# Two attention layers: the loops over batches written out as straight code on all five engines

## The chip, the cores and the metric

The kernel runs on one core of one Trainium2 chip. Its time is the device time in microseconds (us) of one execution. The kernel before takes 3730.19 us, the median of three runs (3727.57 to 3732.10). The core has five engines with an instruction stream each: TensorE (PE, matmuls; PEld are its weight loads), VectorE (DVE), ScalarE (ACT), GpSimd (POOL) and SyncE (SP, which here only issues DMAs). They meet through semaphores alone.

## The reference

`x` is 16 batches of 256 rows of 128. Four blocks follow each other, each added to `x` under a tanh gate: cross-attention with 16 heads of 8 over 1601 keys, a ternary feed-forward, a second cross-attention with an integer mask, and a top-2 mixture of 8 experts. Only the two attentions are touched.

```python
x = x + jnp.tanh(g_xattn[0]) * _L0_xattn_ref(_layernorm(x), ctx, ctx, mask, Wq, bq, Wk, bk, Wv, bv, Wo, bo)
x = x + jnp.tanh(g_ffn[0]) * _L0_ffn_ref(_layernorm(x), W_fc, ln_w, ln_b, W_proj)
x = x + jnp.tanh(g_xattn[1]) * _L1_xattn_ref(ctx, ctx, _layernorm(x), mask, Wq, Wk, Wv, Wo, bo)
x = x + jnp.tanh(g_ffn[1]) * _L1_ffn_ref(_layernorm(x), router_w, w1, w3, w2)
# in an attention, per batch and head
scores = q @ k.T                      # 256 x 1601, depth 8
attn = softmax(where(mask, scores, fill) / sqrt(8))
out = attn @ v                        # then all heads @ Wo.T + bo
```

## The kernel before

`attention(nc, layer, ...)` is called twice and works through the 16 batches in a software pipeline. The body of batch `b` (each engine has its own: `pe_body`, `act_body`, `dve_body`, `pool_body`, `sp_body`) holds five kinds of work, each switched by a flag: `exp` (scores, exponentials and products with the values of batch b), `mx_on` (the maxima of the rows of scores of batch b+1), `prep` (keys and queries of batch b+2), `vals` (values, and in layer 1 the transposed mask, of batch b+1), `epi` (output projection of batch b-1). What belongs to even and odd batches lies in two halves of each buffer, chosen by `par`, which is `b % 2`.

On TensorE a batch is 52 steps (`tau`), 4 groups of head pairs by 13 tiles of 128 keys. A step writes two score banks (line 355; in layer 1 ahead of it the mask, lines 344 and 346, which for the short last tile is line 339), puts in the row-maximum matmuls of the next batch where the table `ROWMAX` says (line 386), and multiplies the exponentials of two steps ago with the values (line 367). Three score banks rotate: ScalarE takes a bank, writes its exponentials (line 528) and counts `evac`, for which TensorE waits before it writes the bank again (`slot`, line 327). At the top of a batch it also waits for the row maxima of that batch, placed into `qx` by a DMA (`max_in`, lines 396 and 397), and in layer 1 for the crossed mask (`mbias_crossed`, lines 402 and 403); lines 397 and 403 are how these two waits appear in the trace. VectorE reduces the row maxima (lines 628 and 633) out of two banks of their own. The last VectorE instruction of a batch is line 655; the stretches "by batch" below run from one start of it to the next.

The 16 batches are: two fill-in bodies (-2 and -1), batches 0 to 13 in the steady form, and three bodies to run out (14, 15, 16). The steady ones are a hardware loop, `Fori`, of 7 turns with two bodies in each, even then odd, on TensorE and ScalarE (`whole_by_slots`, line 829) and on VectorE and GpSimd (`whole_by_batch`, line 839). So a jump back stands ahead of batches 2, 4, 6, 8, 10 and 12. On SyncE (`whole_of_loads`, line 849) batch 0 stands alone, the loop has 6 turns over an odd and then an even batch, and its jumps stand ahead of batches 3, 5, 7, 9 and 11. Within a turn the two bodies are straight code. Addresses that depend on the batch (`bass.ds(...)` with the loop's register) are worked out by the engine at run time: in `dve_body` on line 646, in `pool_body` for `x`, in `sp_body` for the DMAs. The other loops of the kernel, in `ternary_ffn` (line 1047) and `expert_ffn` (line 1181), have the same form.

Of the kernel before, what the change touches and what calls it, by code (L numbers as in the profile page):

```python
# [7 lines left out]
B, S, D = 16, 256, 128  # L8
# [37 lines left out]
NSB = 3  # L46
# [72 lines left out]
def attention(nc, layer, x, stats, ident, ident_bf, d, scratch, kept):  # L119

    first = layer == 0
    with ExitStack() as ctx:
# [602 lines left out]
        def sp_body(par, exp, mx_on, prep, vals, epi, b, more, late):  # L725
# [86 lines left out]
            if exp:  # L812
# [7 lines left out]
        steady = dict(exp=1, mx_on=1, prep=1, vals=1, epi=1)  # L820
        after = [(B - 2, dict(exp=1, mx_on=1, prep=0, vals=1, epi=1)),
                 (B - 1, dict(exp=1, mx_on=0, prep=0, vals=0, epi=1)),
                 (B, dict(exp=0, mx_on=0, prep=0, vals=0, epi=1))]

        def whole_by_slots(eng, body):
            s0 = 0
            for b, flags in before:
                s0 = (s0 + body(b % 2, s0=s0, **flags)) % NSB
            with eng.Fori(0, (B - 2) // 2) as i:
                for par in range(2):  # L830
                    n = body(par, s0=s0, **steady)
                    assert n % NSB == 0
            for b, flags in after:
                s0 = (s0 + body(b % 2, s0=s0, **flags)) % NSB

        def whole_by_batch(eng, body):
            for b, flags in before:
                body(b % 2, b=b, **flags)
            with eng.Fori(0, (B - 2) // 2) as i:
                for par in range(2):  # L840
                    body(par, b=i * 2 + par, **steady)
            for b, flags in after:
                body(b % 2, b=b, **flags)

        def whole_of_loads(eng, body):
            for b, flags in before:
                body(b % 2, b=b, more=1, late=0, **flags)
            body(0, b=0, more=1, late=0, **steady)
            with eng.Fori(0, (B - 4) // 2) as i:
                for k in (1, 2):  # L850
                    body(k % 2, b=i * 2 + k, more=1, late=1, **steady)
            for b, flags in [(B - 3, steady)] + after:
                body(b % 2, b=b, more=0, late=int(b < B - 1), **flags)

        with nc.Block() as block:
            @block.tensor
            def _(eng):
                nonlocal pe
                pe = eng
                pe.sem_inc(evac, NSB)  # L860
                pe.sem_inc(rm_free, 2)
                whole_by_slots(eng, pe_body)

            @block.scalar
            def _(eng):
                nonlocal act
                act = eng
                act.sem_inc(pv_done, LAG)
                act.sem_inc(step_free, 1)
                whole_by_slots(eng, act_body)  # L870

            @block.vector
            def _(eng):
                nonlocal dve
                dve = eng
                whole_by_batch(eng, dve_body)

            @block.gpsimd
            def _(eng):
                nonlocal pool  # L880
                pool = eng
                pool.sem_inc(mbias_free, 2)
                whole_by_batch(eng, pool_body)

            @block.sync
            def _(eng):
                nonlocal sp
                sp = eng
                sp.sem_inc(parts_free, 1)
                sp.sem_inc(mask_used, 1)  # L890
                whole_of_loads(eng, sp_body)
                sp.drain()
# [588 lines left out]
```

## Time and profile before

| what | value |
|---|---|
| median of the runs | 3730.19 us |
| the profiled execution's own time | 3698.14 us, of which 3696.3 us span |
| TensorE matmul busy | 3360.3 us, 91% |
| VectorE, ScalarE, GpSimd busy | 2352.5, 2276.8, 753.3 us |
| mean granted TensorE clock | 0.934 of full |
| layer 0 steady batches | from about 162 to 1280 us |
| layer 1 steady batches | from about 1678 to 3122 us |

[...] A row of the timeline gives start, length, engine, line, operation, what it writes and reads, how many, and in brackets how long the engine stood idle before and what the profile holds to have ended that. "PEq" there is TensorE's own sequencer, "issue" is time in which nothing that the profile shows was waited for. Matmuls are pipelined, so their busy time includes time in which two overlap.

### The profile page before, as it was taken

To read this page: it belongs to the slowest core of one execution; us is meant where nothing else is said; L and a number is where in the kernel's file an instruction comes from. 1 tells how busy PE (TensorE), PEld (TensorE's weight loads), DVE (VectorE), ACT (ScalarE), POOL (GpSimd) and SP (SyncE) were. 2 spreads that over 40 slices of the span, in tenths; PEclk is the share of its full clock that TensorE was granted. 3 is DMA by queue.
4 is the path that set the end of the run, shared out by engine and by line. 5 is a ranking of instruction groups with operands and counts; after the bars stand their busy time and mean duration, and the time that the engine had idled before them with its cause. 6 is when DMAs were issued, how large, how long until landed. Compare 5 with 4: busy or idle time off the path is not lost. (4 is left out here: it accounts for less than half of the span.)

```text
span 3696.3 us, 82020 instructions
## 1 busy us (share of the span) xinstructions
PE 3360.3 (91%) x31648; PEld 1396.6 (38%) x31648; DVE 2352.5 (64%) x4267; ACT 2276.8 (62%) x4426; POOL 753.3 (20%) x675
## 2 busy tenths in 40 slices
PE   1999999999999997669999999998999999969999
PEld 0233333333333333413333333333333333325665
DVE  2787878778787854456656665665656666515555
ACT  0187878878787885415666666666656666752222
POOL 3231212222211201242212222222212222000000
PEclk7599999999999998858999999999989999989999
DMA  5334433334433210173333234444333233110000
GB/s 103 68 64 85 81 75 65 64 70 97 76 78 65 51 18 7 43 116 79 73 70 79 52 77 85 86 86 86 73 66 80 49 78 76 26 36 4 6 6 9
DMA packets 90101, 231.78 MB, mean 63 GB/s; under 512 B 16169, under 2 KB 50393, under 8 KB 83578
## 3 DMA queue, kind: packets, MB, share of 16 engines
q1 hardware_dynamic: 86650, 213.86, 29.4%
q10 hardware_dynamic: 3072, 12.59, 1.5%
q8 instruction: 272, 4.46, 0.5%
q14 instruction: 107, 0.88, 0.1%
HBM read 158.56 MB, written 54.92 MB: 58 GB/s over the span
## 5 line engine op out<-in xcount | busy, mean ns | idle before, releaser
L528 ACT ACTIVATE probs<-a_scores 128x512 f32<-128x512 f32 (+1 forms) x3328 | 1800.8, 597 | 519.7 <-PE a_scores L355 468.1
L633 DVE CUSTOM_DVE_ANT_1 a_masked<-a_rowmax,a_mbias 128x802 bf16<-128x802 f32 x1024 | 996.0, 992 | 629.8 <-PE a_rowmax L386 628.7
L628 DVE TENSOR_REDUCE a_mx<-a_rowmax 128x1 f32<-128x802 f32 x1024 | 985.8, 989 | 303.4 <-PE a_rowmax L386 291.9
L386 PE MATMUL a_rowmax<-kx,qx 49*128 49x401 bf16 x4096 | 1018.6, 352 | 103.3 <-PEq L379 76.2
L367 PE MATMUL a_pv<-probs,vx 128*9 128x256 f32 (+1 forms) x13344 | 1054.0, 388 | 0.6 <-issue 0.2
L355 PE MATMUL a_scores<-qx,kx 52*128 52x256 bf16 (+1 forms) x6656 | 1021.2, 276 | 31.4 <-PEq L397 17.9
L355 PEld LDWEIGHTS a_scores<-qx,kx 52*128 52x128 bf16 (+1 forms) x6656 | 392.6, 97 | 695.8 <-ACT probs L528 290.1
L344 PE MATMUL a_scores<-a_mbiasT,ident_bf 64*64 64x512 bf16 x1536 | 316.9, 402 | 61.9 <-ACT probs L528 41.8
L367 PEld LDWEIGHTS a_pv<-probs,vx 128*9 128x9 f32 (+1 forms) x13344 | 198.5, 88 | 456.6 <-issue 335.0
L386 PEld LDWEIGHTS a_rowmax<-kx,qx 49*128 49x128 bf16 x4096 | 288.9, 96 | 208.8 <-issue 93.4
L664 POOL CAST a_nparts<-a_nm 128x16 bf16<-128x16 f32 x64 | 12.7, 198 | 1562.0 <-POOLq L675 1022.9
L346 PE MATMUL a_scores<-a_mbiasX,ident_bf 64*64 64x512 bf16 x1536 | 317.2, 406 | 0.0
L1276 ACT ACTIVATE f_sg<-f_pg 128x512 f32<-128x512 f32 x128 | 76.3, 597 | 244.7 <-PE f_pg L1235 244.7
L344 PEld LDWEIGHTS a_scores<-a_mbiasT,ident_bf 64*64 64x64 bf16 x1536 | 90.8, 103 | 341.6 <-ACT probs L528 296.3
L479 PE MATMUL a_scores<-a_ctxT,a_wk 128*128 128x400 f32 (+1 forms) x256 | 144.0, 652 | 47.7 <-PEq L477 47.7
L720 POOL TENSOR_SCALAR a_mbias<-a_mask_in 128x1601 bf16<-128x1601 int32 x32 | 180.2, 5632 | 2.4
L1348 DVE TENSOR_TENSOR f_hT<-f_pu,f_sg 128x512 f32<-128x512 f32 x128 | 88.5, 691 | 94.2 <-PE f_pu L1237 90.4
L1235 PE MATMUL f_pg<-f_xnT,f_w 128*128 128x512 f32 x256 | 135.7, 612 | 13.7 <-PEq L1252 11.4
L592 ACT COPY vx<-a_scores 128x512 f32<-128x512 f32 (+1 forms) x128 | 64.7, 505 | 123.9 <-PE a_scores L486 123.9
L486 PE MATMUL a_scores<-a_wv,a_ctxT 128*128 128x128 f32 (+1 forms) x832 | 133.8, 303 | 0.0
L1246 PEld LDWEIGHTS f_po<-f_w,f_hT 128*128 128x128 f32 x1024 | 123.1, 192 | 26.8 <-issue 26.8
L1237 PE MATMUL f_pu<-f_xnT,f_w 128*128 128x512 f32 x256 | 133.0, 602 | 0.0
(139 smaller groups left out, 2285.4 us busy)
## 6 DMA issues: line engine op xcount, KB each, us to landing
key_parts<-a_kparts SPq DMA_DIRECT2D x64, 600.4 KB, 8.8
kx<-key_parts SPq DMA_DIRECT2D x128, 300.2 KB
a_ctxT<-in_ctxT SPq DMA_DIRECT2D x32, 800.5 KB, 4.5
kx<-key_parts SPq DMA_DIRECT2D x128, 200.1 KB
a_mask_in<-in_mask SPq DMA_DIRECT2D x16, 1601.0 KB, 17.1
kx<-key_parts SPq DMA_DIRECT2D x128, 100.1 KB
qx<-query_parts SPq DMA_DIRECT2D x128, 96.0 KB
a_mbiasX<-a_mbiasT ACTq DMA_DIRECT2D x32, 384.0 KB, 5.5
```

The source lines that it names most:

```text
L344: nc.tensor.matmul(scores[bank_a][rows, :], ident_bf[rows, rows], mbiasT[rows, par, t:t + 1, :].broadcast_to([64, 2, S]), start=True, stop ...
L346: nc.tensor.matmul(scores[bank_b][across, :], ident_bf[rows, rows], mbiasX[rows, par, t:t + 1, :].broadcast_to([64, 2, S]), start=True, st ...
L355: mm = nc.tensor.matmul(scores[bank][0:w, pp * S:(pp + 1) * S], kx[at:at + ROWS, par, p, t * P:t * P + w], qx[at:at + ROWS, par, p, :], st ...
L367: mm = nc.tensor.matmul(pv[at:at + DH + 1, 0:S], vx[0:w, of, t, 2 * (2 * g + pp) + j, :], probs[0:w, (2 * tau + j) % NPB, pp * S:(pp + 1) ...
L386: mm = nc.tensor.matmul(rowmax[k % 2][:, 512 * c:512 * c + RMW], qx[at:at + MAX_ROW, nxt, p, qt * P:(qt + 1) * P], kx[at:at + MAX_ROW, nxt ...
L479: nc.tensor.matmul(scores[bank][:, 0:KW[i]], wk[:, :], ctxT[:, par, KO[i]:KO[i] + KW[i]], start=True, stop=True).then_inc(filled, 1)
L486: mm = nc.tensor.matmul(scores[bank][0:w, (t - a) * D:(t - a + 1) * D], ctxT[:, nxt, t * P:t * P + w], wv[:, :], start=True, stop=True)
L528: nc.scalar.activation(probs[0:w, u % NPB, :], scores[bank][0:w, :], ACT.Exp, scale=SCALE)\
L628: nc.vector.tensor_reduce(mx[:, qt, j, p, half:half + 1], src, AX.XY, ALU.max)\
L633: nc.vector.tensor_tensor_reduce(masked[:, k % 2], src, over, 1.0, LOWEST, ALU.add, ALU.max, mx[:, qt, j, p, half:half + 1]).then_inc(rm_f ...
L720: ins = nc.gpsimd.tensor_scalar(mbias[:, par, qt, :], mask_in[:, qt, :], 0.0, MASKED, ALU.is_equal, ALU.mult)
L1235: nc.tensor.matmul(pg[k % 2][:, :], w1[:, e, c * P:(c + 1) * P], xnT[:, par, :], start=True, stop=True).then_inc(gates_ready, 1)
```

## The change

The three helpers that order the bodies no longer open a loop: batches 0 to 13 are written out with their number as a constant, with the same flags, the same `par`, and the same conditions for SyncE's loads. No body is touched; the order within each engine's stream stays as it was executed before.

```diff
--- before.py
+++ after.py
@@ -826,31 +826,20 @@
             s0 = 0
             for b, flags in before:
                 s0 = (s0 + body(b % 2, s0=s0, **flags)) % NSB
-            with eng.Fori(0, (B - 2) // 2) as i:
-                for par in range(2):
-                    n = body(par, s0=s0, **steady)
-                    assert n % NSB == 0
-            for b, flags in after:
+            for b, flags in [(b, steady) for b in range(B - 2)] + after:
                 s0 = (s0 + body(b % 2, s0=s0, **flags)) % NSB
 
         def whole_by_batch(eng, body):
             for b, flags in before:
                 body(b % 2, b=b, **flags)
-            with eng.Fori(0, (B - 2) // 2) as i:
-                for par in range(2):
-                    body(par, b=i * 2 + par, **steady)
-            for b, flags in after:
+            for b, flags in [(b, steady) for b in range(B - 2)] + after:
                 body(b % 2, b=b, **flags)
 
         def whole_of_loads(eng, body):
             for b, flags in before:
                 body(b % 2, b=b, more=1, late=0, **flags)
-            body(0, b=0, more=1, late=0, **steady)
-            with eng.Fori(0, (B - 4) // 2) as i:
-                for k in (1, 2):
-                    body(k % 2, b=i * 2 + k, more=1, late=1, **steady)
-            for b, flags in [(B - 3, steady)] + after:
-                body(b % 2, b=b, more=0, late=int(b < B - 1), **flags)
+            for b, flags in [(b, steady) for b in range(B - 2)] + after:
+                body(b % 2, b=b, more=int(b + 3 < B), late=int(0 < b < B - 1), **flags)
 
         with nc.Block() as block:
             @block.tensor
```

First place: TensorE at the end of the first loop body pair of layer 0 (the difference between the two programs; `kx`, `qx` are keys and queries, `probs` the exponentials, `vx` the values).

```order
 L355 MATMUL a_scores<-qx,kx 65x256 x2
 L367 MATMUL a_pv<-probs,vx 9x256 x4
-L829 REGISTER_ALU
-L829 COMPARE_AND_BRANCH
+L355 MATMUL a_scores<-qx,kx 128x256 x2
+L386 MATMUL a_rowmax<-kx,qx 128x401 x2
+L355 MATMUL a_scores<-qx,kx 128x256 x2
+L386 MATMUL a_rowmax<-kx,qx 128x401 x2
+L367 MATMUL a_pv<-probs,vx 9x256 x4
+L355 MATMUL a_scores<-qx,kx 128x256 x4
```

The register count and the conditional jump are gone, and the next batch's matmuls stand there in their place; the same happens at each of the 7 turns. In the whole program TensorE's rows grow from 2583 to 10185.

Second place: ScalarE in layer 1, at the start and in the middle of the steady batches, before.

```order
L604 DMA a_mbiasX<-a_mbiasT 64x3072
L605 DMA a_mbiasX<-a_mbiasT 64x3072
L829 UNCONDITIONAL_BRANCH
L528 ACT_TABLE_LOAD
L528 ACTIVATE probs<-a_scores 128x512 x3
L533 COPY outT<-a_pv 128x256
...
L528 ACTIVATE probs<-a_scores 128x512 x21
L528 ACTIVATE probs<-a_scores 65x512 x2
L829 REGISTER_ALU
L829 COMPARE_AND_BRANCH
```

And with the change, at the same two places.

```order
L604 DMA a_mbiasX<-a_mbiasT 64x3072
L605 DMA a_mbiasX<-a_mbiasT 64x3072
L528 ACT_TABLE_LOAD
L528 ACTIVATE probs<-a_scores 128x512 x3
L533 COPY outT<-a_pv 128x256
...
L528 ACTIVATE probs<-a_scores 128x512 x21
L528 ACTIVATE probs<-a_scores 65x512 x2
L528 ACTIVATE probs<-a_scores 128x512 x3
L533 COPY outT<-a_pv 128x256
```

The load of the function table for `Exp` stood inside the loop, at its top, and so in each of the 7 turns; in the straight code it stands once, ahead of batch 0.

## Rows read from the trace of the kernel before

**Rows 1.** Head of the page, and the two queues that fetch instructions: packets, MB, share.
```profile
span 3696.3 us, 82020 instructions
...
q8 instruction: 272, 4.46, 0.5%
q14 instruction: 107, 0.88, 0.1%
```

**Rows 2.** Busy time by stretch, layer 0: batches 2, 3, 4, 6, 8, 10, 12.
```profile
core 0: us, PE busy (x) PEld busy (x) DVE busy (x) ACT busy (x) POOL busy (x), PEclk, DMA share, GB/s
321.21:406.35 85.14, 82.21 (x814) 30.69 (x816) 63.20 (x70) 64.17 (x124) 17.81 (x19) 0.92 0.36 70
406.35:482.35 76.00, 75.41 (x805) 28.74 (x803) 63.07 (x70) 63.55 (x124) 17.80 (x19) 1.00 0.41 78
482.35:565.95 83.60, 80.56 (x814) 30.39 (x816) 63.20 (x70) 63.85 (x124) 17.80 (x19) 0.94 0.37 71
641.95:723.92 81.97, 79.20 (x814) 30.00 (x816) 63.20 (x71) 63.75 (x124) 17.80 (x19) 0.96 0.37 73
799.91:883.35 83.44, 80.54 (x814) 30.36 (x816) 63.20 (x70) 63.85 (x124) 17.80 (x19) 0.94 0.36 72
959.34:1041.33 81.99, 79.19 (x814) 29.99 (x816) 63.20 (x70) 63.75 (x124) 17.81 (x19) 0.96 0.39 73
1117.33:1203.73 86.40, 83.59 (x814) 31.25 (x816) 63.20 (x71) 64.17 (x124) 17.80 (x19) 0.90 0.36 69
```

**Rows 3.** The same, layer 1: batches 2, 3, 4, 6, 8, 10, 12.
```profile
1877.40:1988.00 110.60, 101.57 (x1040) 39.91 (x1042) 64.38 (x135) 69.29 (x131) 25.80 (x20) 0.94 0.35 72
1988.00:2085.75 97.75, 94.96 (x1030) 38.04 (x1029) 64.18 (x135) 67.85 (x130) 25.79 (x20) 1.00 0.40 81
2085.75:2192.98 107.23, 100.15 (x1040) 39.08 (x1042) 64.38 (x135) 69.30 (x131) 25.81 (x20) 0.95 0.36 74
2290.73:2398.88 108.15, 101.21 (x1040) 39.23 (x1042) 64.37 (x134) 69.29 (x131) 25.80 (x20) 0.94 0.35 74
2497.83:2609.30 111.47, 101.76 (x1040) 39.91 (x1042) 64.37 (x135) 69.30 (x131) 25.80 (x20) 0.94 0.35 71
2707.04:2820.17 113.13, 104.41 (x1040) 40.41 (x1042) 64.37 (x135) 69.31 (x131) 25.79 (x20) 0.91 0.35 70
2917.92:3024.71 106.79, 100.17 (x1040) 38.99 (x1042) 64.38 (x135) 69.29 (x131) 25.80 (x20) 0.95 0.37 75
```

**Rows 4.** Waits: engine, line, released by: us in total, times, longest.
```profile
PE a_scores L355 <- PEq L397: 17.9, 6, 3.2
...
PE a_scores L344 <- PEq L403: 15.9, 6, 2.8
...
PE a_scores L355 <- issue: 9.8, 6, 2.9
```

**Rows 5.** TensorE in order of time around the first jump back of layer 0.
```profile
start us, us, engine line op out<-in xcount [idle before <-releaser]
320.24 0.62 PE L367 MATMUL a_pv<-probs,vx 128*9 128x256 f32 x8
323.89 0.38 PE L355 MATMUL a_scores<-qx,kx 52*128 52x256 bf16 x2 [3.03 <-PEq L397]
324.04 0.66 PE L386 MATMUL a_rowmax<-kx,qx 49*128 49x401 bf16 x4
324.38 0.61 PE L355 MATMUL a_scores<-qx,kx 52*128 52x256 bf16 x2
```

**Rows 6.** Stretches behind that jump and at a stall inside batch 2, layer 1.
```profile
323.80:337.00 13.20, 13.11 (x70) 4.12 (x72) 5.38 (x7) 6.51 (x13) 0.00 (x0) 0.52 0.01 3
1923.80:1926.50 2.70, 0.09 (x4) 0.09 (x1) 0.00 (x0) 0.37 (x1) 0.00 (x0) 1.00 0.85 163
```

**Rows 7.** TensorE weight loads behind the first and last jump of layer 1.
```profile
1882.65 0.13 PEld L386 LDWEIGHTS a_rowmax<-kx,qx 49*128 49x128 bf16 x2 [2.09 <-DVE a_mx L633]
...
2923.39 0.13 PEld L386 LDWEIGHTS a_rowmax<-kx,qx 49*128 49x128 bf16 x2 [2.39 <-issue]
```

**Rows 8.** ScalarE at the first jump of layer 1; its table loads on L528.
```profile
1879.46 1.28 ACT L528 ACT_TABLE_LOAD   x1 [2.19 <-issue]
...
L528 ACT ACT_TABLE_LOAD  x7: 1283/1283/1283, 1659.6 to 2919.9; - x7
```

**Rows 9.** VectorE queue on L646: address arithmetic in the loops.
```profile
L646 DVEq FUSED_REGOPS  x112: 65/93/105, 163.3 to 3025.9; - x112
```

**Rows 10.** ScalarE at the first batch of layer 0.
```profile
161.76 0.60 ACT L528 ACTIVATE probs<-a_scores 128x512 f32<-128x512 f32 x1 [24.02 <-PE a_scores L355]
```

## The prediction

> **What bounds the kernel now.** I read first the busy times by stretch, one stretch for each batch, then the waits of TensorE, then the order of time around the places where it stood still.
>
> An odd batch of layer 0 takes 76.0 us at a granted clock of 1.00, with TensorE busy 75.4, ScalarE 63.6 and VectorE 63.1 (batch 3, the second stretch in [rows 2]); an odd batch of layer 1 takes 97.75 us at 1.00, with TensorE busy 95.0 (batch 3 again, the second stretch in [rows 3]). So at its full pace each layer is bound by TensorE's stream and by the three banks that pass between it and ScalarE. The even batches do the same work: within 1.5 us ScalarE, VectorE and GpSimd are busy as long. Yet they take 82.0 to 86.4 us in layer 0 and 106.8 to 113.1 in layer 1, at clocks of 0.90 to 0.96. The reader is to see that the gap comes and goes with parity, and that parity here is the same as "a jump back stands ahead of it".
>
> The waits say where it begins. TensorE stood before its first score matmul of a batch 6 times in layer 0, 17.9 us in all, and 6 times before its first mask matmul in layer 1, 15.9 us [rows 4]. Six is the number of jumps back in a layer. [...]
>
> **The change part by part.**
>
> *The jumps and loop counts go on each engine*: on TensorE 12 taken jumps back, and the entries and exits of two loops. I price the taken ones by the whole excess of an even batch over an odd one, since that holds the stall, the slow clock and all that follows. Layer 0: the six even batches are 85.14, 83.60, 81.97, 83.44, 81.99 and 86.40, together 502.5; six times 76.0 is 456.0; excess 46.5 us [rows 2]. Layer 1: 110.60, 107.23, 108.15, 111.47, 113.13 and 106.79, together 657.4; six times 97.75 is 586.5; excess 70.9 us [rows 3]. Sum 117.4 us.
>
> What it is made of, as a cross-check. In layer 0 17.9 us are the stalls [rows 4], which leaves 28.6, or 4.8 a jump, for the slow stretch. By the clock, 13.2 us at 0.52 lose 13.2 x 0.48 = 6.3 us behind the first jump, and that batch's excess without its stall is 9.1 - 3.0 = 6.1 us [rows 2, 5, 6]. It closes. In layer 1 the jump stalls are 15.9 [rows 4]. A second stall of 2.1 to 2.4 us (it is 2.09 at the first of the six jumps, 2.39 at the last, up to 2.64 between) follows some 3 us later, before the second row-maximum weights [rows 7]; six of it, at their mean of about 2.3, are 14 us. The rest, 41 us, is slow clock and the stalls of the next paragraph.
>
> *Stalls inside a batch.* Of the 9.8 us that TensorE lost to nothing visible before score matmuls [rows 4], the one at 1926.5 us (2.63 us) stands in batch 2 of layer 1, while the DMA engines are 0.85 busy and no compute engine works [rows 6]; batches 8 and 10 have one of up to 2.9 at the same instruction. These three batches are longer than the other three by (110.60 + 111.47 + 113.13) - (107.23 + 108.15 + 106.79) = 13.0 us, 4.3 each [rows 3]. I take them for blocks of instructions that come late while the DMA queues are full. That isn't tied to the jump for certain, and straight code fetches as much: the two queues moved 5.34 MB for 82020 executed instructions, 65 bytes each [rows 1], while the program itself, with its loops, is far smaller. So each turn of a loop was already fetched anew, and the change adds no fetching. All three may vanish (they occur only in batches that follow a jump) or all may stay; bounds 0 and 13.0 us. I leave one, 4.3 us, since none of the 14 odd batches and no batch of layer 0 has one.
>
> [...]
>
> *ScalarE's table loads in layer 1 go from 7 to 1*: 6 x 1.283 = 7.7 us of ScalarE [rows 8]. At nothing of their own: the load at 1879.46 us comes while TensorE itself has just begun to fill a bank (its stall ended at 1879.8), and ends at 1880.74, when the first banks are full. If that cover goes with the stall the load is gone too, so nothing is late in its place. It is part of the 70.9 already.
>
> *VectorE's address arithmetic*: 112 x 93 ns = 10.4 us over both layers [rows 9], hidden behind VectorE's waits for row maxima (busy 63 of 76 and 64 of 97.75 us a batch). Price nothing; were VectorE the bound it would be 10 us to the good. GpSimd (18 and 26 us busy a batch) and SyncE lose the same few instructions. Every DMA is issued in the same place of SyncE's queue. SyncE's own jumps stood ahead of odd batches from batch 3 on, and batch 3 of either layer runs with TensorE idle for 0.6 and 2.8 us in all [rows 2, 3], so they were hidden.
>
> *Entries.* Before batch 0 of layer 0 ScalarE is idle 24.02 us for scores [rows 10]: TensorE waits there for the row maxima, whose chain the change leaves alone. Nothing saved, nothing lost. What comes late when the stalls are gone? The odd batches answer: they run without a stall behind batches that had one. Shortening the even ones by 6 to 15 us takes that much slack from loads issued a batch ahead; no odd batch waits for a load now although its own loads have no more time than the new even ones will. Zero, with the late block above as the reserve.
>
> Sum: 117.4 - 4.3 = 113.1 us. Against the profiled execution, 3698.1 - 113.1 = 3585.0. The median of the runs is 32 us above the profiled one, for a reason that the profile can't show; I take the gain as it is: 3730.2 - 113.1 = 3617.1.
>
> **Rivals.**
> *Late blocks spread (B).* Straight code passes block borders at shifting places of a batch, so more of them may fall into the full DMA queues of layer 1. For: three stalls at one fixed place, in six chances. Against: 14 odd batches without one. With one in every second of the 14 steady batches of layer 1 it is 7 x 4.3 = 30 us: 3643.
> *The clock dips for reasons of its own (C).* Only the stalls go: 17.9 + 15.9 + 14 = 47.8, hence 3682. Against: every dip of the steady batches begins at a stall, and odd batches hold 1.00 for 76 and 98 us. For: no stretch of the profile shows 1.00 for a thousand microseconds, as would be asked now.
> *The jump isn't the cause (D).* What TensorE waits for at the top of a batch is also the placed maxima and, in layer 1, the mask. If these are late in even batches only, the change does nothing: 3730. Against: the same waits stand at the top of odd batches, which show no idle time; and VectorE, GpSimd and SyncE do nothing that depends on parity. [...]
> *Slower (E).* [...] The change turns into a loss from 117.4 / 4.3 = 27 late blocks on, of the 272 that the first queue fetched [rows 1]; with two in each of the 28 steady batches it is 56 x 4.3 = 241, so 3730 - 117 + 241 = 3854. Against: 3 late now, and the fetched amount doesn't grow.
> *More than forecast (F).* If part of the 32 us between the profiled execution and the median are longer jump stalls, say half, 3601.
>
> **How the numbers follow.** Forecast 0.64, B 0.14, F 0.07, C 0.06, D 0.04, E 0.05. The forecast's own range, with none or all three of the stalls left, is 3613 to 3626. The range for 8 in 10 takes in F, the forecast and most of B: 3599 to 3652. About 0.2% (7 us) is what a measurement can tell from no change. Faster by more than that: forecast, B, F, C, 0.91; within: most of D, 0.03; slower: E and a remnant, 0.06.
>
> **What would show it.** In the profile after: no idle time over 2 us on TensorE at the top of a batch; granted clock 1.00 in batches 1 to 14 of both layers and a mean above 0.95 for the whole; even batches at 76 and 98 us; one table load on ScalarE in the second attention; the first instruction queue at no more than 272 packets. Clock dips without stalls would prove C, stalls of 2 to 3 us amid the batches B or E, stalls at unchanged places D. The forecast is wrong if even batches don't come down to within 2 us of the odd ones.

## The result, and the profile after

| | median us | lowest to highest | runs |
|---|---|---|---|
| before | 3728.88 | 3706.74 to 3732.1 | 4 |
| after | 3619.89 | 3593.29 to 3643.42 | 4 |

After is 0.9735 of before (95% interval 0.9697 to 0.9773), 109 us less by the medians and 99 by the ratio. The forecast was 3617.1 in a range of 3599 to 3652. The profiled execution of after, the fastest of its four, has a span of 3591.5 us, 104.8 less than the 3696.3 of before; its own time is 3593.29 us, where 3585.0 was forecast.

The head of the page of after, with its clock row, and the two queues that fetch instructions (packets, MB, share); they answer to [rows 1]:

```profile
span 3591.5 us, 81516 instructions
...
PE 3300.7 (92%) x31648; PEld 1384.4 (39%) x31648; DVE 2351.4 (65%) x4267; ACT 2266.2 (63%) x4420; POOL 753.7 (21%) x675
...
PEclk7599999999999998858999999999999999989999
...
q8 instruction: 245, 4.01, 0.5%
q14 instruction: 121, 0.99, 0.1%
```

Straight code needed fewer fetched blocks on the first queue (245 for 272) and a few more on the second; together 5.00 MB for 5.34. TensorE is busy for 92% of a shorter span.

The busy time by batch shows where the 104.8 us came from. Batches 2 and 3 of layer 0, then 3, 4, 9 and 12 of layer 1; columns as in [rows 2, 3]:

```profile
320.71:396.72 76.01, 75.77 (x811) 29.02 (x811) 63.10 (x71) 63.55 (x124) 17.81 (x19) 1.00 0.40 78
396.72:472.71 75.99, 75.75 (x811) 29.02 (x811) 63.09 (x70) 63.55 (x124) 17.80 (x19) 1.00 0.41 78
...
1927.33:2029.03 101.70, 96.94 (x1036) 39.16 (x1037) 64.20 (x135) 67.94 (x130) 25.80 (x20) 0.98 0.39 78
2029.03:2126.78 97.75, 95.34 (x1036) 38.24 (x1037) 64.57 (x134) 67.84 (x130) 25.80 (x20) 1.00 0.40 81
2518.49:2620.14 101.65, 97.44 (x1036) 39.17 (x1038) 64.20 (x134) 67.85 (x130) 25.80 (x20) 0.98 0.39 78
2816.84:2919.84 103.00, 98.54 (x1036) 39.26 (x1038) 64.19 (x135) 68.06 (x130) 25.80 (x20) 0.97 0.36 77
```

Every batch from 1 to 13 of layer 0 now takes 75.99 to 76.01 us, so the whole 46.5 us of [rows 2] are gone, and 2.1 us more in batches 0 (1.6) and 13 (0.6). In layer 1 the steady batches 1 to 13 take 97.75 to 98.94, but for 3, 9 and 12. The excess over 97.75 in batches 2 to 13 is 15.9 us, of which these three hold 13.1; before it was 70.9 in the even batches [rows 3] and 1.2 in batch 7. That is 56.2 us less in batches 2 to 13. In sum 46.5 + 2.1 + 56.2 = 104.8; the other parts of the program differ by at most 1.4 us each, in both directions, and cancel.

What stands in the three batches, TensorE in order of time (start, duration, engine, line, idle before and its releaser):

```profile
1970.36 2.03 PE L486 MATMUL a_scores<-a_wv,a_ctxT 128*128 128x128 f32 x8 [2.33 <-issue]
...
2559.42 0.59 PE L367 MATMUL a_pv<-probs,vx 128*9 128x256 f32 x2 [1.78 <-issue]
...
2857.13 0.27 PE L355 MATMUL a_scores<-qx,kx 52*128 52x256 bf16 x1 [2.04 <-issue]
```

and the stretches at the first of them:

```profile
1966.00:1970.40 4.40, 2.07 (x27) 0.58 (x19) 1.97 (x4) 1.79 (x4) 0.00 (x0) 1.00 0.93 298
1970.40:1974.00 3.60, 3.60 (x18) 2.26 (x18) 0.21 (x1) 1.05 (x2) 0.00 (x0) 0.53 1.01 364
1974.00:1980.00 6.00, 6.00 (x73) 2.40 (x72) 4.47 (x9) 4.24 (x9) 0.00 (x0) 1.00 0.13 50
```

They look like the stalls inside the batch before [rows 6]: nothing in the trace that TensorE waits for, DMA engines full (0.93), then some microseconds at a clock of 0.53 of full. But they stand in other batches, at three different lines. No idle time of TensorE over 1 us is left at the tops of the batches.

### The profile page after: what moved, and what is told of

Same layout as the page of the kernel before. It is cut to its first block and busy times, and to the rows that moved or that the text cites. A ratio compares the mean times of both kernels' runs of the same rounds, so it can differ in the third digit from the quotient of the medians.

```text
span 3591.5 us, 81516 instructions
## 1 busy us (share of the span) xinstructions
PE 3300.7 (92%) x31648; PEld 1384.4 (39%) x31648; DVE 2351.4 (65%) x4267; ACT 2266.2 (63%) x4420; POOL 753.7 (21%) x675
## 3 DMA queue, kind: packets, MB, share of 16 engines
q8 instruction: 245, 4.01, 0.5%
## 5 line engine op out<-in xcount | busy, mean ns | idle before, releaser
L528 ACT ACTIVATE probs<-a_scores 128x512 f32<-128x512 f32 (+1 forms) x3328 | 1798.9, 597 | 469.6 <-PE a_scores L355 418.0
L386 PE MATMUL a_rowmax<-kx,qx 49*128 49x401 bf16 x4096 | 1003.5, 348 | 93.2 <-PEq L379 76.4
L367 PE MATMUL a_pv<-probs,vx 128*9 128x256 f32 (+1 forms) x13344 | 1037.6, 383 | 2.5 <-issue 2.0
L355 PE MATMUL a_scores<-qx,kx 52*128 52x256 bf16 (+1 forms) x6656 | 1008.8, 274 | 5.8 <-issue 2.0
L367 PEld LDWEIGHTS a_pv<-probs,vx 128*9 128x9 f32 (+1 forms) x13344 | 198.1, 88 | 448.6 <-issue 325.6
L344 PE MATMUL a_scores<-a_mbiasT,ident_bf 64*64 64x512 bf16 x1536 | 313.9, 398 | 47.0 <-ACT probs L528 43.2
L344 PEld LDWEIGHTS a_scores<-a_mbiasT,ident_bf 64*64 64x64 bf16 x1536 | 90.4, 103 | 321.1 <-ACT probs L528 302.7
L479 PE MATMUL a_scores<-a_ctxT,a_wk 128*128 128x400 f32 (+1 forms) x256 | 131.4, 601 | 47.5 <-PEq L477 47.5
```

Of the source, the lines that this page charges most:

```text
L344: nc.tensor.matmul(scores[bank_a][rows, :], ident_bf[rows, rows], mbiasT[rows, par, t:t + 1, :].broadcast_to([64, 2, S]), start=True, stop ...
L355: mm = nc.tensor.matmul(scores[bank][0:w, pp * S:(pp + 1) * S], kx[at:at + ROWS, par, p, t * P:t * P + w], qx[at:at + ROWS, par, p, :], st ...
L367: mm = nc.tensor.matmul(pv[at:at + DH + 1, 0:S], vx[0:w, of, t, 2 * (2 * g + pp) + j, :], probs[0:w, (2 * tau + j) % NPB, pp * S:(pp + 1) ...
L386: mm = nc.tensor.matmul(rowmax[k % 2][:, 512 * c:512 * c + RMW], qx[at:at + MAX_ROW, nxt, p, qt * P:(qt + 1) * P], kx[at:at + MAX_ROW, nxt ...
L528: nc.scalar.activation(probs[0:w, u % NPB, :], scores[bank][0:w, :], ACT.Exp, scale=SCALE)\
```

## Experiment 1: which engine's jump is it?

**TensorE alone straight (e1).** The kernel before with

```diff
         def whole_by_slots(eng, body):
 ...
+            if eng is pe:
+                for b in range(B - 2):
+                    n = body(b % 2, s0=s0, **steady)
+                    assert n % NSB == 0
+                for b, flags in after:
+                    s0 = (s0 + body(b % 2, s0=s0, **flags)) % NSB
+                return
             with eng.Fori(0, (B - 2) // 2) as i:
```

> Only TensorE's batches are written out; the other four engines keep their loops. Theory A (the price of a jump is TensorE's own; the other engines' jumps are covered): even batches of layer 0 at 76.0 us and of layer 1 at 97.8 us, profiled span near 3590, gain about 105 us. Theory B (every engine's jump has a price, and it shows once TensorE no longer stalls at the same moment): ScalarE is idle about 2.2 us at each of its 12 jumps and loads a table of 1.28 us at six, TensorE runs out of score banks after about 0.5 us, so even batches are 2 to 6 us longer than odd ones, and the gain is about 60 to 80 us.

Measured: 3659.79 us (3650.4 to 3672.25), ratio 0.9855 (0.9818 to 0.9891): by the medians 62 us of the change's 109, by the ratios 54 of 99. The 3 us at the tops are gone, but in layer 0 the even batches are still 77.4 to 82.1 us and in layer 1 102.8 to 110.6. Not all of the latter is at the tops: stalls inside batches are here too, and the odd batches 3, 9 and 11 are together 16.2 us over 97.75. TensorE and then ScalarE at the jump ahead of batch 2 of layer 1, in the trace of e1:

```profile
1847.77 0.62 PE L367 MATMUL a_pv<-probs,vx 128*9 128x256 f32 x8
1851.08 0.37 PE L344 MATMUL a_scores<-a_mbiasT,ident_bf 64*64 64x512 bf16 x1 [2.69 <-ACT probs L528]
...
1845.98 1.08 ACT L528 ACTIVATE probs<-a_scores 65x512 f32<-65x512 f32 x2 [0.70 <-PE a_scores L355]
1849.04 1.28 ACT L528 ACT_TABLE_LOAD   x1 [1.99 <-PE a_pv L367]
1850.34 1.08 ACT L528 ACTIVATE probs<-a_scores 128x512 f32<-128x512 f32 x2
```

ScalarE stands still 1.99 us, loads its table for 1.28 us and only then begins; TensorE has filled its banks and waits 2.69 us for the first exponential. The value matmuls that the row names as the releaser ended at 1848.39, 0.65 us before the load began; that the idle time is ScalarE's own jump is an inference here, and g3 below confirms it. So there is a second price, of 2 us against TensorE's 3, which stood in the shadow of TensorE's. In layer 0, which has no table load at that place, the same wait is 1.44 us:

```profile
321.51 0.28 PE L355 MATMUL a_scores<-qx,kx 52*128 52x256 bf16 x1 [1.44 <-ACT probs L528]
```

**All but TensorE straight (e2).** The edit is the mirror image: the loop is kept for `eng is pe`, and the other engines get the straight code of the change.

> TensorE keeps its loop, the other four engines are straight. Theory A and B both: TensorE's 12 stalls of 2.5 to 3.2 us and the slow clock behind them stay, excess of even batches about 46 us in layer 0 and 60 to 71 us in layer 1, span 3680 to 3700, gain 0 to 10 us (six table loads of 1.28 us gone). Rival (the stalls come from ScalarE's or VectorE's jumps): gain 100 us and no stall at the top of TensorE's even batches.

Measured: 3716.41 us (3711.11 to 3731.81), ratio 0.9993 (0.9975 to 1.0011). No gain; each jump of TensorE keeps its stall, as here ahead of batch 2 of layer 0:

```profile
326.97 0.38 PE L355 MATMUL a_scores<-qx,kx 52*128 52x256 bf16 x2 [3.32 <-PEq L397]
```

Taken by parts and by the medians, TensorE's share is worth 62 us, that of the others 5.5, which is not told apart from nothing, and both together 109. They don't add, since the jumps lie side by side and the longest decides.

**TensorE and ScalarE straight (g2).** As e1, with `if eng is pe or eng is act:`.

> The kernel before with TensorE's and ScalarE's programs straight and the loops of VectorE, GpSimd and SyncE kept. e1 (TensorE alone) kept even batches 1.4 to 6 us long in layer 0 and 5 to 13 in layer 1, with TensorE waiting for the probabilities of ScalarE. Theory: ScalarE's own jump and its table load are what is left; then this kernel runs as the changed one, 3600 to 3645, ratio 0.968 to 0.980, even batches of layer 0 at 76 us. Rival: the jump of VectorE (or of GpSimd) is as late and stands behind ScalarE's; then the even batches stay above 77 us and the time stays with e1, 3645 to 3665.

Measured: 3609.52 us (3599.41 to 3636.53), ratio 0.9721 (0.9691 to 0.9751). That is the changed kernel's gain within both intervals. The loops of VectorE, GpSimd and SyncE cost almost nothing: batch 2 of layer 0 in g2,

```profile
320.03:396.54 76.51, 75.91 (x811) 29.01 (x811) 63.11 (x70) 63.55 (x124) 17.80 (x19) 1.00 0.38 77
```

is 0.5 us over 76.00, and the other five even ones 0.4 each, 2.7 us in layer 0. Behind that jump TensorE's weight loads wait once 0.63 us for VectorE's maxima, a wait that after doesn't have there. So two of five engines hold nearly all of it.

## Experiment 2: what is a jump's price made of?

**A loop whose head is announced (e3, g3).** All loops are kept; with `hint_back_edge` TensorE has one instruction more, a note of the jump to come, at the top of each turn of the two attention loops. The trace of e3 records it on L829 as BRANCH_PREFETCH_HINT, 14 times, 31 ns each by the median:

```diff
-            with eng.Fori(0, (B - 2) // 2) as i:
+            with nc.Fori(0, (B - 2) // 2, engines=[eng.engine], hint_back_edge=eng is pe) as i:
```

> [...]
> The kernel before, all loops kept, with the announcement of the loop's head on TensorE and on ScalarE (e3 had it on TensorE alone: 3666, even batches of layer 0 77.4 to 77.6 us). If what ScalarE loses at its jump is the late block of the loop's head, it goes too, and the even batches of layer 0 fall to 76.0 to 76.6 us, with 3635 to 3650 in all. If it is the table load of 1.28 us that stands behind the jump, the even batches stay at 77.4 and the time at 3655 to 3670.

With the note on ScalarE too (`eng is pe or eng is act`): 3658.69 us (3650.39 to 3666.28), ratio 0.983 (0.98 to 0.9858). The even batches of layer 0 come to 76.56 to 77.12 us, and ScalarE's idle time ahead of its table loads is gone. The groups of these loads, first in e1 and then in g3 (busy, mean ns, idle before and what ended it):

```profile
L528 ACT ACT_TABLE_LOAD x7 | 9.0, 1283 | 13.6 <-PE a_pv L367 12.1 <-issue 1.5
```

```profile
L528 ACT ACT_TABLE_LOAD x7 | 9.0, 1283 | 1.8 <-issue 1.5
```

12.1 us at six jumps are 2.0 each; with the note they are 0. The loads remain, and layer 0, which has none, gained, so the first of the two theories holds: what ScalarE lost was the late block. By its total alone the run would have spoken for the second: 3658.69 lies in that one's 3655 to 3670, and 9 us above the 3635 to 3650 of the first, because of layer 1. The batches and the idle times decide. There the announced head is only the first block; TensorE stops at the next, whose packet starts at 1840.93 us, 1.1 behind the jump, and lands at 1842.15. Weight loads of g3 just behind the head of batch 2:

```profile
1841.34 0.10 PEld L355 LDWEIGHTS a_scores<-qx,kx 52*128 52x128 bf16 x1
1843.53 0.09 PEld L355 LDWEIGHTS a_scores<-qx,kx 52*128 52x128 bf16 x1 [2.10 <-issue]
```

That is the "second stall" of [rows 7], and it is there in g3 near the top of each even batch of layer 1 (1.8 to 2.4 us). In both traces the stall inside batch 2 follows it after 769 of TensorE's recorded instructions, which is 3 x 256 + 1. Layer 1's even batches stay at 105.5 to 114.7 us.

**An idle time without a jump (f4).** The changed kernel, where in the even batches of layer 0 TensorE first waits for two fills of a scratch tile by GpSimd:

```diff
+            if first and exp and mx_on and prep and par == 0:
+                pe.drain().then_inc(pause_asked, 1)
+                pe.wait_ge(pause_over, 1)
+                pe.sem_inc(pause_over, -1)
```

> The changed kernel, straight, with a pause and no jump: at the top of each even batch of layer 0 from batch 0 on TensorE drains and waits for two memsets on GpSimd of about 0.4 us each, which start once GpSimd has split the maxima (about 1.6 us behind the end of the batch); TensorE idle about 2.5 to 3 us. Theory P (the slow clock is the answer to the idle time, whoever makes it): clock 0.50 for 8 to 16 us behind each pause, even batches 81 to 86 us, 6 x 5 to 9 = 30 to 55 us in layer 0. Rival (the clock answers to what comes with a jump, such as an emptied queue or a fetch): clock stays at 1.00, even batches 78.5 to 79 us.

Measured: 3658.27 us (3651.97 to 3666.63), ratio 0.9837 (0.9785 to 0.9888). The two fills took 0.47 us each, the idle time came out at 3.38 us each, and the granted clock behind it falls as it does behind a jump (0.50 and 0.80 in the 12 us behind it here, 0.52 in the 13.2 us behind the first jump of before [rows 6]). TensorE's row (L403 is here the line that was L397, moved by the added ones), and the four stretches around and behind it:

```profile
329.79 0.38 PE L357 MATMUL a_scores<-qx,kx 52*128 52x256 bf16 x2 [3.38 <-PEq L403]
```

```profile
326.00:332.00 6.00, 2.62 (x26) 0.77 (x20) 2.18 (x4) 1.83 (x4) 1.72 (x6) 0.84 0.00 1
332.00:338.00 6.00, 6.00 (x35) 1.61 (x31) 3.07 (x5) 3.20 (x6) 0.00 (x0) 0.50 0.01 3
338.00:344.00 6.00, 6.00 (x48) 2.48 (x44) 2.89 (x3) 3.53 (x8) 0.00 (x0) 0.80 0.00 0
344.00:350.00 6.00, 6.00 (x61) 2.52 (x60) 4.03 (x6) 4.60 (x10) 1.81 (x4) 1.00 0.01 1
```

The even batches take 82.5 to 86.7 us, as before the change [rows 2], the odd ones 76.00. An idle time of 3.4 us of TensorE that no jump makes costs 6.5 to 10.7 us here, about what a jump's costs, since a slow clock of changing length comes on top. Rival C of the prediction (the clock dips for reasons of its own) is thereby out for layer 0.

## Experiment 3: what are the stalls inside the batches?

I counted TensorE's instructions from the program's text up to each stall, by what the trace records for each: two rows for a bf16 matmul, its weight load and itself (1536 matmuls and 1536 loads on L344), four for an f32 one (the four value matmuls that the text has for a step, `L367 ... x4`, are eight matmuls in the trace, with eight loads: 13344 and 13344 on L367), one for each operation on a semaphore or branch (1643 semaphore operations and 6 branches in after; the 128 semaphore operations that f3 adds make it 1771). In after, the stalls of batches 3, 9 and 12 stand 854, 815 and 795 instructions behind the start of their batch, and in the whole program at 202, 203 and 203 modulo 256. The trace, counted independently of the text, bears this out: from the first of these stalls to the second TensorE's recorded instructions are 12801, from the second to the third 6400, which is 50 times 256 (and one) and 25 times 256. The stall inside batch 2 before the change [rows 6] and the second stall of [rows 7] stand at 204 modulo 256. A packet of the first instruction queue, q8, is 4.01 MB / 245 = 16.4 KB. Between 1745 and 3001 us of after there are 107 of them, and from the start of the first to that of the last 27136 of TensorE's rows: 256.0 for each packet. So one packet holds a block of 256 instructions of TensorE, 64 bytes each. At the three stalls the packet starts 445, 426 and 413 rows behind the one before (at 1967.84, 2556.12 and 2853.78 us) and takes 1.11, 1.89 and 1.71 us; TensorE goes on 1.4 to 1.6 us after it has landed. So the stalls are taken for borders of fetched blocks, which f3 below tests. A batch of layer 1 has 2140 instructions, more than eight blocks, and the border moves by 92 from batch to batch. In this trace only borders that fall some 760 to 860 instructions into the batch, where the DMA engines are full (0.90 to 0.99 busy in the 4 us before TensorE stopped in batches 3, 9 and 12), are late, and not all of these: batches 1, 4 and 6 have one there and stay clean, that of batch 6 with the DMA engines 0.97 busy around it.

Most of the borders pass without a stall (3 of the 107 above cost more than 1 us): 78 of these packets start 14 to 112 of TensorE's rows behind a border, which is 144 to 242 rows ahead of the next one, so the blocks are asked for ahead. But at some of those that meet full DMA engines TensorE stood idle for 1.2 to 4.7 us in these runs.

**The borders moved by 128 (f3).** The changed kernel with 64 pairs of semaphore instructions (+1, then -1) on TensorE ahead of layer 1.

> The changed kernel with 128 semaphore instructions that do nothing in sum on TensorE ahead of layer 1's batches, so that all block borders of layer 1 stand 128 instructions earlier in the program. Theory L: batches 3, 9 and 12 are free of their stalls (their borders come at 727, 687 and 667 instructions); the batches whose borders now lie in the full stretch are 2 (819 instructions in), 5 (799), 8 (779), 10 (851), 13 (831), and about half of these stall 2 to 3 us, each at its border exactly. Span 3585 to 3600. Rival: stalls in batches 3, 9 and 12 at the same matmuls.

Measured: 3620.32 us, the median of three runs (3606.86 to 3649.63); a fourth took 3662.86 and is not in the ratio, 0.9716 (0.9651 to 0.9781). Batches 3 and 9 are clean at 97.76 us, and batch 12 has no stall at its old place. The stalls are now in 5, 8, 10 and 11, with a shorter one (1.64 us) in 7. Two of them:

```profile
2193.22 0.50 PE L386 MATMUL a_rowmax<-kx,qx 49*128 49x401 bf16 x2 [4.22 <-issue]
...
2491.99 0.38 PE L486 MATMUL a_scores<-a_wv,a_ctxT 128*128 128x128 f32 x1 [2.67 <-issue]
```

The first four stand at 74 or 75 modulo 256 when the 128 added instructions are left out of the count, 758 to 850 instructions into their batch: 203 - 128 = 75. The one in batch 7 stands at 870, again at the border. A shift of the code by 128 shifted the stalls by 128. That settles what they are. Of the five batches that I had named, 5, 8 and 10 stalled, 2 and 13 did not, and 11 I had not named. Batches 2 and 12 are long as well (103.2 and 112.3 us), but for another reason, which comes with the next run.

**The same kernel once more (g4).**

> The changed kernel once more, for a second trace of the same program (its runs so far lie between 3593 and 3643). If the block of instructions that comes late is set by the place of the border in the program, the waits stand at the same instructions of batches 3, 9 and 12 of layer 1. If it is chance which of the borders is late, they stand at other borders, but still at places 202 to 204 modulo 256 of TensorE's program, and the spread of the times is that of their number and of the slow clock behind them.

One execution, 3611.54 us, profiled. The stalls stand at the same three instructions, with other lengths (TensorE's weight loads, then matmuls), and two shorter ones have come, in batches 6 (1.24 us) and 11 (1.54), at the same place modulo 256, 1346 and 887 instructions into the batch:

```profile
1985.37 0.97 PEld L486 LDWEIGHTS a_scores<-a_wv,a_ctxT 128*128 128x128 f32 x8 [3.38 <-issue]
...
2576.94 0.93 PE L367 MATMUL a_pv<-probs,vx 128*9 128x256 f32 x2 [1.51 <-issue]
...
2877.11 0.27 PE L355 MATMUL a_scores<-qx,kx 52*128 52x256 bf16 x1 [3.96 <-issue]
```

So the place is set by the program; what varies is how late the block at each border is, from nothing to 4 us, and the clock behind it. Batch 2 of layer 1 shows the latter: in after 98.62 us, in g4 112.29. In both traces TensorE's weight loads are idle 1.7 to 1.9 us at the same place: a DMA issue of ScalarE on L605 takes 1.19 us in after and 1.36 in g4, where the median of the 16 is 0.616, and the next exponential is late. The issue of after, then that of g4:

```profile
1899.39 1.19 ACTq L605 DMA_DIRECT2D a_mbiasX<-a_mbiasT  x1
```

```profile
1900.43 1.36 ACTq L605 DMA_DIRECT2D a_mbiasX<-a_mbiasT  x1
```

In g4 alone a slow clock follows (TensorE's wait, then stretches behind it):

```profile
1902.61 0.10 PEld L344 LDWEIGHTS a_scores<-a_mbiasT,ident_bf 64*64 64x64 bf16 x1 [1.89 <-ACT probs L528]
```

```profile
1906.00:1912.00 6.00, 6.00 (x40) 1.76 (x36) 2.06 (x5) 2.44 (x5) 0.00 (x0) 0.50 0.00 0
...
1924.00:1930.00 6.00, 6.00 (x44) 1.53 (x41) 2.23 (x6) 2.17 (x4) 0.00 (x0) 0.50 0.00 0
1930.00:1936.00 6.00, 6.00 (x48) 1.86 (x48) 2.92 (x6) 2.71 (x5) 0.00 (x0) 0.55 0.01 3
```

Nearly 30 us at half the clock, 14 us lost to an idle time of 1.9. Whether it comes isn't told by the length of the idle time; why it came in one run and not in the other stays open. This wait, some 1540 instructions into a batch, is a second kind of stall and no block border of TensorE. In f3 it stands in batches 2 and 12, where L605 took 1.31 and 1.85 us, and behind the latter TensorE ran 30 us at a clock of 0.53. Such stretches may account for much of the 50 us between the fastest and the slowest run of after; only the fastest of the four was traced, so this isn't shown.

**The mask's load moved (f1).** The changed kernel, with the load of layer 1's mask (1601 KB) issued behind the first half of the key parts, to take it away from the stretch in which blocks are late.

> The changed kernel, but in layer 1 SyncE issues the 1.6 MB mask load of batch b+2 behind the loads of the first half of the keys and queries and no longer ahead of the staging writes, so the DMA engines carry 17 us less between 33 and 50 us of a batch. Theory L (the stalls inside batches are blocks of TensorE's instructions that come late behind full DMA queues): the three stalls of 1.8 to 2.9 us in batches 3, 9 and 12 vanish or shrink under 1 us, layer 1 batches at 97.8 to 98.5 us, span about 3578 to 3582. Rival (they are not tied to the DMA load): stalls at the same three instructions, span 3591. Rival on the other side: the later mask makes VectorE wait for its bias at the top of the next batch, batches longer than 98 us.

Measured: 3623.55 us (3613.57 to 3641.4), ratio 0.9734 (0.9684 to 0.9784), not told apart from after. The stalls of batches 3 and 9 vanished; that of 12 stayed (1.76 us), and two new ones stand about 1470 to 1490 instructions into batches 10 and 13 (1.84 and 3.40 us on TensorE), all at 203 modulo 256. The DMA engines are 0.82 to 0.87 busy in the 3 to 5 us ahead of these three stalls, while around the border of batch 3, which is clean now, their share falls from 0.85 to 0.09. The load took the late stretch along with it, and batch 10 had some 25 us of slow clock. The wait on L605 came in four batches (0, 3, 8 and 11, where the issue took 1.72 to 1.89 us), and batches 8 and 11 took 109 us each. A failure as an improvement, and evidence that full DMA engines are the other condition.

**The borders kept away (f2).** The changed kernel; TensorE's program goes on at one fixed place of a block at the top of each steady batch of layer 1, so that no border falls between 730 and 986 instructions behind it. That is one instruction more for each of the 14 batches, a branch that took 0.30 to 0.41 us in the trace of f2 (L832).

```diff
+TOP = 38
...
             for b, flags in [(b, steady) for b in range(B - 2)] + after:
+                if eng is pe and not first and b < B - 2:
+                    eng.addr_align(256, offset=TOP, max_nops=0)
```

> The changed kernel, with the first TensorE instruction of each steady batch of layer 1 laid 38 places behind the start of a block of 256 instructions, so that every batch has its block borders 218, 474, 730 and 986 instructions in, and none between 780 and 860, where all late ones stood. The padding is jumped over. Theory L: no stall over 1.5 us inside any batch of layer 1; at the 14 tops a jump into the next block, which was asked for ahead already, under 1 us each. Span 3578 to 3590. Rival (the stalls follow the batch or its buffers): batches 3, 9 and 12 stall as before. Rival on the other side: the jump over the padding costs 2.5 to 3 us like the loop's, 14 x (3 + 5) = 110 us, span 3700.

Measured: 3588.07 us (3584.71 to 3590.02), ratio 0.9646 (0.9598 to 0.9694): 5 us between lowest and highest, for 50 in after. The median is 32 us below that of after, the profiled execution only 5 below after's, which was the fastest of its four. The three batches, 3, 9 and 12:

```profile
1934.89:2032.64 97.75, 95.33 (x1036) 38.24 (x1037) 64.19 (x134) 67.85 (x130) 25.79 (x20) 1.00 0.38 81
2524.07:2621.89 97.82, 95.33 (x1036) 38.24 (x1038) 64.20 (x134) 67.85 (x130) 25.79 (x20) 1.00 0.38 81
2818.00:2915.76 97.76, 95.34 (x1036) 38.24 (x1038) 64.19 (x134) 67.84 (x130) 25.80 (x20) 1.00 0.40 81
```

Nothing is left of the three stalls, and no other border is late in the trace. But the wait on ScalarE's DMA issue isn't there either (the issue takes 0.73 us at most, 0.62 in g1 below), though nothing in f2 touches it; whether the placement removed that too, or it didn't happen to come in the two traced executions, isn't shown. So how much of the 32 us is the borders' is open.

## Experiment 4: a version faster than both

**Both feed-forward blocks straight as well (e4).** After, with `for n in range(...)` for the three loops of these blocks. The two taken jumps of TensorE in each took 0.22 to 0.23 us in the trace of before (L1047, L1181), where those of the attentions took 3.31 to 3.61.

> The changed kernel with the loops of the two feed-forward blocks written out as well. The ternary block has 2 taken jumps on each engine, the expert block 2 (and ScalarE's table is loaded 3 times there). At 4 to 9 us a jump as in the attentions the time is 15 to 30 us below the changed kernel (profiled span 3591.5 to about 3570). Rival: the blocks' bodies hide the jumps (their loops are short, and their loop head may still be held), gain under 5 us.

Measured: 3596.74 us (3586.72 to 3625.16), ratio 0.9689 (0.9635 to 0.9743). The median is 23 us below that of after, but the intervals overlap and the profiled execution was not faster (3597.6 us span), since its borders lie elsewhere: batch 1 of layer 1, clean in after, took 104.22 us with

```profile
1778.08 1.87 PE L486 MATMUL a_scores<-a_wv,a_ctxT 128*128 128x128 f32 x8 [4.74 <-issue]
```

which is at 202 modulo 256 again; batch 12 stalls too, a multiple of 256 recorded instructions later. A code change anywhere ahead of layer 1 deals out new late blocks there, and comparing e4 with after compares two such deals.

**e4 with f2's placement (g1).**

> The kernel after the change, with the loops of both FFN blocks straight as in e4 and, in layer 1, TensorE's batches begun at the same place of a fetch block as in f2. If the two act apart, the gains add: f2 measured 0.9646 of the kernel before (3588) and e4 some 23 us less than the change itself; so about 3565, 3555 to 3580, with no wait of TensorE over 1.5 us inside the batches of layer 1. If e4's gain was chance of placement (its late blocks lay elsewhere than after's), the time is f2's, 3580 to 3595. If the placement of f2 only worked by luck, late blocks are back and the time is above 3600.

Measured: 3576.36 us (3574.81 to 3582.24), ratio 0.9618 (0.9594 to 0.9641), 143 us less than before in the same comparison and the best here. All steady batches 1 to 13 of layer 1 in one row, 13 times 97.77 us:

```profile
1739.92:3010.89 1270.97, 1239.40 (x13444) 497.24 (x13445) 834.36 (x1742) 881.50 (x1690) 335.12 (x260) 1.00 0.40 81
```

With the placement fixed on both sides, straight feed-forward blocks are worth 12 us by the medians, which come from two comparisons, and 6 by the profiled spans; I had expected 23 from e4, which was in part its deal. The time lies in the 3555 to 3580 that I had expected if the gains add, near the upper end.

## Why the prediction was right, and where it wasn't

- **The excess of the even batches goes (117.4 us): right.** All 46.5 us of layer 0 went, and the stalls at the tops and behind them with their slow clock in layer 1. e2 and f4 show the chain: a late block, TensorE idle, a slow clock. These markers held: no idle time over 2 us at a top, 76 us in layer 0, one table load, 245 packets, a mean clock of 0.953. Two didn't in layer 1: the clock is 0.97 or 0.98 in batches 3, 9 and 12, and batch 12, at 103.0 us, is not within 2 us of the clean odd ones.
- **Stalls inside a batch (taken: one left, 4.3 us; bounds 0 and 13.0): the term that was mis-sized.** What is left in layer 1 is 15.9 us, 13.1 of it in batches 3, 9 and 12. The price of one was right (4.4 us each, 4.3 taken); the number was not, three for one, and 2.8 us stand in other batches, 0.9 of them behind ScalarE's DMA issue in batch 2. That is beyond the bound that I had set, since I took the stalls of before for a set of three of which some would stay. They are drawn anew by the place of each border. The odd batches that I used as evidence (14 clean ones) could not tell: in a loop of two batches the borders always fall on the same instructions, and by the count above the odd body has none 760 to 860 instructions in. With straight code a border falls 760 to 860 instructions into six of the batches 1 to 13 (1, 3, 4, 6, 9 and 12), and three of these were late. Rival B had this mechanism with one late block in every second batch; it was fewer than one in four. 117.4 - 15.9 + 1.2 (batch 7) + 2.1 (batches 0 and 13 of layer 0) = 104.8, the measured difference.
- **"Price an even batch by its whole excess" hid a fact.** I wrote the jumps' price under TensorE, and the other engines' at nothing for VectorE, GpSimd and SyncE. The sum was right because whole batches were compared with whole batches. By e1, TensorE's part alone is 62 us of 109; ScalarE's jump, 2.0 us each, becomes late once TensorE's stall is gone. I had said of its table load that it would go with its cover; it did, but only because ScalarE's loop went too.
- **VectorE's address arithmetic and the rest at nothing: right** to within 2.7 us in layer 0 (g2).
- **The 32 us between the profiled execution and the median of before,** carried over as they were: after's median is 27 us above its profiled execution. That made up 5 of the 8 us that the gain of the profiled execution fell short (104.8 for 113.1), so that the median came within 2.8 us of the forecast. This closeness is luck, with 50 us between the runs of after. f2's spread of 5 us suggests where such a distance comes from: late blocks and the slow clock behind them.
- **Rivals.** C fell for layer 0 with after itself, whose clock there is 1.00 from batch 1 on, and f4 (why a slow clock follows one short idle time and not another is open, see g4), D with e1 and e3 (the kernel waits for the block, not for maxima or the mask), E with the 3 late blocks out of some 110 borders in layer 1's batches 1 to 13. TensorE's taken compare-and-branch took 0.34 to 0.39 us in e3, where the block was at hand, and 3.31 to 3.61 in before; with the head announced no wait of its queue is left at the tops of layer 0, while unannounced it was 2.9 to 3.3 us.

## What to carry to other kernels

Look at batches of equal work by a table of stretches: an excess that follows the turns of a loop is the loop's, and its price is the idle time plus the slow clock behind it. Before crediting one engine, ask which other engine jumps at the same moment, since equal delays side by side hide each other and only going together do they pay. A stall with no releaser that wanders when code elsewhere changes was here a fetch border meeting full DMA engines: count instructions modulo 256, and move the borders away before comparing versions that differ by less than 1%.

## What was unexpected of the hardware

- A fetched block held TensorE up for 1.2 (g4) to 4.7 us (e4) in straight code. In the 4 us before TensorE stopped the DMA engines were 0.77 (e4) to 1.03 (g4, f3) busy; other borders met as much and weren't late. Full engines are not the whole condition either: in g3, with its loops, batch 9 of layer 1 lost 1.2 us at a border with the engines 0.17 busy in the 4 us before.
- TensorE's idle time of 1.9 us (of its weight loads) was followed by a slow clock of nearly 30 us (14 us lost) in one execution, and one of 1.7 us by none in another, at the same instruction of the same program.
- Announcing the head of a loop took the whole wait of about 3 us away on TensorE (e3) and 2.0 on ScalarE (g3), but only up to the next block's border.
- A DMA issue of ScalarE on L605 took 0.616 us by the median and up to 1.36 (g4), 1.85 (f3, followed by 30 us at a clock of 0.53) or 1.89 (f1) when the DMA engines were loaded (0.98 busy in the 2 us at that of g4), and the exponential behind it waited.
